# Four sparse graph attention layers: 321 edge chunks in place of 333, and the last four tiles of a layer in two units

**Profiler page.** How to read it: one execution, slowest core, us unless ns; L and a number is a source line. 1 busy time by engine, 2 the same in 40 slices (tenths; PEclk the granted TensorE clock), 3 DMA queues, 4 the chain that set the end, 5 groups by cost and what they waited for, 6 DMA issues and landing times.

```text
span 2705.6 us, 59822 instructions
## 1 busy us (share of the span) xinstructions
PE 1413.3 (52%) x23450; PEld 1301.3 (48%) x23450; DVE 1715.0 (63%) x5458; ACT 989.1 (37%) x2125; POOL 1693.8 (63%) x2145
## 2 busy tenths in 40 slices
PE   0266555444443355456345455626776865456445
PEld 0265544444442254456245445626776764355345
DVE  6978899999996244446234445715665774566456
ACT  5467788888884011122111112201222230112122
POOL 2176665545445777776477777467777726577774
PEclk9999999999999966667566666656555556767676
DMA  8679999999994344344344444334353423435343
GB/s 291 243 286 368 365 385 401 397 401 385 405 402 176 88 118 124 93 128 99 84 123 107 117 111 110 87 75 127 102 134 99 123 55 93 109 97 146 104 128 83
DMA packets 168848, 498.37 MB, mean 184 GB/s; under 512 B 32712, under 2 KB 103616, under 8 KB 151152
## 3 DMA queue, kind: packets, MB, share of 16 engines
q1 hardware_dynamic: 121360, 404.83, 40.8%
q0 software_dynamic: 47200, 89.64, 15.3%
HBM read 450.01 MB, written 44.34 MB: 183 GB/s over the span
## 4 chain that ended last, share of the span: by engine, by line
POOL 47%; issue 18%; DVE 12%; PE 9%; DMA 7%; ACT 6%; SPq 1%; DVEq 0%; ACTq 0%; POOLq 0%
POOL arena L995 43%; DVE arena L1601 6%; ACT arena L1305 4%; DMA owner_dram<-arena 4%; PE AG L1040 3%; DMA arena<-in_adj 2%; PE AG L1177 2%; PE PT L1040 2%; POOL arena L941 2%; POOL arena L961 1%; DVE arena L1836 1%; DMA arena<-table,columns 1%; PE HN L644 1%; DVE stats L592 0%; DVE arena L1575 0%
## 5 line engine op out<-in xcount | busy, mean ns | idle before, releaser
L995 POOL DMA_INDIRECT arena<-table,columns x1332 | 1256.8, 944 | 567.4 <-issue 411.1
L1601 DVE FIND_INDEX8 arena<-ones,arena 128x8 uint32<-128x136 bf16 (+15 forms) x592 | 635.5, 1080 | 0.0
L1177 PE MATMUL AG<-arena 128*128 128x129 f32 (+2 forms) x2664 | 554.4, 379 | 103.0 <-DVE arena L1836 102.1
L1177 PEld LDWEIGHTS AG<-arena 128*128 128x128 f32 x2664 | 495.9, 280 | 113.4 <-DVE arena L1836 113.0
L1305 ACT ACTIVATE arena<-arena 128x896 bf16<-128x896 int32 (+17 forms) x656 | 511.5, 862 | 51.6 <-DMA arena<-in_adj 40.0
L1119 PE MATMUL D<-slot_mask,ident_b 128*128 128x16 bf16 (+3 forms) x252 | 48.7, 193 | 495.4 <-issue 407.7
L1699 DVE TENSOR_TENSOR arena<-PT,arena 128x768 bf16<-128x768 f32 (+10 forms) x81 | 75.1, 927 | 355.5 <-DMA arena<-table,columns 355.5
L961 POOL TENSOR_SCALAR arena<-iota_row,arena 128x128 bf16<-128x128 f32 x333 | 194.3, 601 | 160.8 <-DMA owner_dram<-arena 156.3
L1119 PEld LDWEIGHTS D<-slot_mask,ident_b 128*128 128x128 bf16 x252 | 27.4, 109 | 509.7 <-issue 421.9
L1383 ACT ACTIVATE arena<-arena 128x1536 f32<-128x1536 bf16 (+6 forms) x120 | 166.1, 1387 | 244.9 <-PE AG L1177 244.9
L1040 PE MATMUL AG<-arena 128*128 128x3 bf16 x5960 | 171.2, 167 | 81.5 <-issue 47.4
(11 more groups left out here) (176 smaller groups left out, 2276.4 us busy)
## 6 DMA issues: line engine op xcount, KB each, us to landing
arena<-in_adj SPq DMA_DIRECT2D x128, 2048.0 KB, 11.1
arena<-table,columns POOLq DMA_INDIRECT x1332, 2.6
table<-hs SPq DMA_DIRECT2D x48, 270.0 KB
arena<-turned_dram SPq DMA_DIRECT2D x20, 512.0 KB
arena<-owner_dram SPq DMA_DIRECT2D x20, 512.0 KB
arena<-turned_dram SPq DMA_DIRECT2D x24, 384.0 KB
arena<-owner_dram SPq DMA_DIRECT2D x24, 384.0 KB
arena<-turned_dram SPq DMA_DIRECT2D x24, 320.0 KB
```

The source lines that it names most:

```text
L995: pool.indirect_dma_start(out=rows[0:n, c, :], out_offset=None, in_=tables[l], in_offset=bass.IndirectOffsetOnAxis(ap=columns[0:n, unit.ch ...
L1177: op = nc.tensor.matmul(AG[:, 256 * (t % 4):256 * (t % 4) + wide], turned32[n % 2][:, (c - first) * P:(c - first + 1) * P], rows[:, c, 0:w ...
L1601: op = nc.vector.max_index(where[:, i % 2, r, :], ones[:, 0:8], flags[i % 2][:, places[r]:places[r] + bounds[r + 1] - bounds[r] + 8])
```

**Old kernel.**

| | before |
|---|---|
| median of 3 runs | 2705.72 us (2704.97 to 2707.47) |
| profiled execution, its own time | 2707.06 us |
| span of its profile | 2705.6 us |
| TensorE matmul busy | 1413.3 us (52%) |
| VectorE busy | 1715.0 us (63%) |
| ScalarE busy | 989.1 us (37%) |
| GpSimd busy | 1693.8 us (63%) |

**Computes.**

```python
x: (8192, 128) float32          adj: (8192, 8192) int32, 0 or 1
_w = (1.0 + arange(8192)) ** (-0.5);  _w = _w / _w.mean()
adj = uniform(8192, 8192) < clip(0.000488281 * _w[:, None] * _w[None, :], 0, 1)

def layer(h, adj, W, a):        # layers 0 and 1; layer 2 drops weights under 1e-4, scales
    h = h @ W                   # by the degree and applies elu; layer 3 has 4 heads and elu
    e = leaky_relu((h @ a_src)[:, None] + (h @ a_dst)[None, :])
    e = where(adj > 0, e, NEG_INF)
    return softmax(e, axis=1) @ h

for l in range(4):
    h = maximum(layernorm(x), 0)
    x = x + layer_l(h, adj, W_l, a_l)
```

**Modification.**

`tile_chunks` gives twelve tiles one chunk less: tiles 41 to 45 have 3 in place of 4, tiles 21 to 23 have 4 in place of 5, tile 13 has 5 in place of 6, tile 9 has 6 in place of 7, tile 6 has 7 in place of 8, and the list of the eight heaviest rows has 7 in place of 8. That makes 321 chunks. The list of those rows has now an odd number of chunks and is built in pieces of two, so its last piece has one; the number of pieces stays 4 and 13. The grouping of the last tiles of a layer goes from [60, 61], [62], [63] to [60, 61], [62, 63], which makes 27 units.

```diff
 def tile_chunks(t):
-    for first, chunks in ((46, 3), (24, 4), (14, 5), (10, 6), (7, 7), (5, 8), (4, 9), (3, 10), (2, 12), (1, 15)):
+    for first, chunks in ((41, 3), (21, 4), (13, 5), (9, 6), (6, 7), (5, 8), (4, 9), (3, 10), (2, 12), (1, 15)):
...
-HUB_CHUNKS = (8, 26)
+HUB_CHUNKS = (7, 26)
...
-hub_pieces = [Piece(0, c, HUB_PIECE, c, k) for k, c in enumerate(range(0, HUB_CHUNKS[0], HUB_PIECE))]
-hub_pieces += [Piece(1, c, HUB_PIECE, HUB_CHUNKS[0] + c, len(hub_pieces) + k)
-               for k, c in enumerate(range(0, HUB_CHUNKS[1], HUB_PIECE))]
+HUB_PIECES = [-(-chunks // HUB_PIECE) for chunks in HUB_CHUNKS]
+hub_pieces = [Piece(i, k * HUB_PIECE, min(HUB_PIECE, HUB_CHUNKS[i] - k * HUB_PIECE), i * HUB_CHUNKS[0] + k * HUB_PIECE,
+                    i * HUB_PIECES[0] + k) for i in range(2) for k in range(HUB_PIECES[i])]
...
-GROUPING = [[t] for t in range(8)] + [[t, t + 1] for t in range(8, 24, 2)] + [list(range(t, t + 4)) for t in range(24, 60, 4)] + [[60, 61], [62], [63]]
+GROUPING = [[t] for t in range(8)] + [[t, t + 1] for t in range(8, 24, 2)] + [list(range(t, t + 4)) for t in range(24, 60, 4)] + [[60, 61], [62, 63]]
...
-                    n = HUB_CHUNKS[piece.item] // HUB_PIECE
+                    n = HUB_PIECES[piece.item]
```

**Estimate beforehand.** The prediction took GpSimd's issue of the gathers to set the time in the four layers. Gathers 59, joined tiles 14 and the pass over the adjacency 2 make 75 us, so 2705.7 - 75 = 2631 us, range 2616 to 2648.

**Outcome.** Faster: a run takes 3.8% less time than it did.

| | before | after |
|---|---|---|
| median | 2705.34 us (2704.83 to 2707.47, 4 runs) | 2601.84 us (2599.29 to 2606.21, 4 runs) |
| profiled execution, its own time | 2707.06 us | 2606.21 us |
| span of its profile | 2705.6 us | 2604.5 us |
| gathers issued | 1332 | 1284 |

The ratio is 0.9616 (95% interval 0.9601 to 0.9631): 103.5 us faster, where 75 us were forecast.

The account below looks back on a forecast made before the run.

Parts of the forecast that it names:

- the 48 gathers that are no longer issued: In the four layers, 12 gathers dropped in each shorten the chain by 1.18 to 1.25 us apiece, say 59 us.
- the pass over the adjacency: Filling the first 12 or 13 slices, bound by the DMA engines at 9 tenths; twelve fewer chunks give 2 us.
- the other engines keep up: In the four layers GpSimd's issue of gathers sets the time, so a chunk not gathered saves its whole pitch.
- waits for compute: Saved gathers could turn into waits of GpSimd for compute, which would leave some 2660 us.
- The joined unit: Tiles 62 and 63 joined take a round out of each layer's tail: 2 us last layer, 4 each other, about 14.
- The dense branch: If one tile exceeds the tighter room, the adjacency is read again in each layer: over 3900 us, chance 3%.

**Why the change gave 103.5 us and not 75.**

**The main cause of the gain was named and sized rightly.** It is the 48 gathers that are no longer issued: 56.5 of the 101.1 us between the two traces. The rest is, to within 0.3 us, 20.4 us of waits for sums, 14.6 us at the ends of the layers and 9.9 us in the pass over the adjacency. The forecast said that each of the 48 gathers that are no longer issued shortens the chain by its whole pitch of 1.18 to 1.25 us, 59 us in all. In the trace GpSimd's gathers are busy 1215.0 us for 1256.8 (-41.8) and the gaps between them 396.4 us for 411.1 (-14.7): 56.5 us, or 1.18 us each. With one chunk less for tiles 41 to 45 alone (20 gathers) the kernel ran at 0.9907 of the time before, 25 us faster (21 to 30), 1.26 us for each.

**The step that failed: "the other engines keep up", so no wait of GpSimd for compute was in the sum.** The forecast put at nothing what the change would take off these waits, and the traces showed 20.4 us. The trace before the change has 21.0 us of GpSimd waiting for TensorE's sums, 17.4 us of them in one wait of layer 3. This is a wait for a place and not for the rate. In layer 3 the ring for gathered rows, a buffer that is used over again from its start, holds 70 chunks and the first four units had 71, so the fourth unit waited until the first one, the 34 chunks of the heaviest tile, had been summed. The owners' ring is for one of the two one-hot matrices of each chunk, and TensorE waits for both before a unit's scores. It holds 48 chunks and the first two units had 49, so TensorE stood 27.3 us for the second unit's owners before it could end the first unit's sums. One chunk less in the first unit makes both fit exactly, and the wait of 17.4 us is gone. It also makes the first five units fit the 79 chunks that the ring for rows holds in layer 2, where 3.6 us of waits went. In the whole launch GpSimd's waits for sums went from 21.0 to 0.6 us. With that one chunk taken away alone the kernel ran 27 us faster (23 to 32; ratio 0.9899). In its trace the four gathers and their gaps are 4.2 us less and the waits for sums 20.7 us less. With all the change kept but both rings made one chunk too short the waits came back (22.3 us) and the kernel ran some 19 us slower than the changed one. With only the ring for rows shorter the wait was 7.7 us in layer 3 and TensorE did not wait for owners, so both rings share the gain. What the owners' ring would cost alone wasn't run.

That the waits would shrink could be worked out ahead, from the sizes of the units and of the two rings. The forecast took an average (GpSimd on the chain for the most part, the gathers at a steady pitch late in the layer) for the whole layer, and showed no stretch near its start. It even named waits for compute only as a way in which gain would be lost, where existing waits were gain to be had. The Trainium skill, Perfetto Trace Analysis, section Optimization Strategy, tells the reader to look for gaps on the engine of interest within the regime and for the semaphore behind each. This trace agrees: one gap of 17.4 us on that engine held a sixth of the change's 103.5 us.

**A term that was mis-sized: the pass over the adjacency, ahead of the first gather, 2 us forecast, 8 to 10 us in the traces.** The forecast argued that this pass is bound by the DMA engines, since they are 9 tenths busy. They are at 96% from 250 to 400 us and at 100% from 400 to 600 us, but a busy share isn't a bound: from 600 to 860 us, at 90%, half of the chain of waits is one line of VectorE.

```profile
by line: DVE arena L1601 49.8%; issue 9.4%; ACT arena L1305 9.3%; DMA arena<-in_adj 4.7%; PE AG L1040 4.1%; DMA owner_dram<-arena 2.7%; POOL arena L961 2.1%; DVE arena L1575 1.4%; DVE stats L592 1.4%; DVE arena L1579 1.2%; POOL arena L941 1
```

From 50 to 150 us the DMA engines are busy only 59 to 66% (columns: window, length, busy us and instructions of TensorE, weight loads, VectorE, ScalarE and GpSimd, clock, DMA share, GB/s):

```profile
50.00:100.00 50.00, 3.28 (x12) 2.81 (x12) 49.59 (x172) 23.25 (x64) 2.20 (x6) 1.00 0.66 254
100.00:150.00 50.00, 26.23 (x867) 25.38 (x868) 43.30 (x132) 26.82 (x57) 23.50 (x30) 1.00 0.59 218
```

From 100 to 250 us the chain before the change runs mostly over the building of the heavy tiles' lists:

```profile
by line: PE PT L1040 21.5%; PE AG L1040 14.5%; POOL arena L941 14.4%; issue 14.2%; ACT arena L1305 8.7%; DMA owner_dram<-arena 8.5%; POOL arena L961 5.8%; PE PT L1068 2.2%; PE HN L644 1.5%; DVE arena L1601 1.5%; PE D L1024 1.5%; ACT arena L
```

Fewer chunks there can shorten that. With one chunk less for tiles 6, 9, 13 and 21 to 23 alone the kernel ran 38 us faster (34 to 43), where its 24 gathers are worth 28 to 30, and the first gather started at 855.2 us, against 857.9 to 863.1 us in four kernels that keep those tiles' chunks and 851.7 to 853.4 us in three that have lost all twelve. The means, 861 and 852.6, are 8 us apart. The heavy rows' own chunk gave nothing (863.1). Most of the lead was there when the 23rd list of 65 was started, 5.8 us against 1.4 to 2.7 us in those that keep the chunks. But there is one trace of each kernel, and traces of programs that have built the same lists so far differ by some 3 us. So it is likely, not shown, that the early tiles give most of the 8 us, and how much the five late tiles add isn't settled.

**The joined unit: 14 us forecast, 14.6 us in the traces.** The forecast gave 2 us to the last layer and 4 us to each of the other three, from the 4.26 us between the weightings of the two old units. The waits for the next table fell by 12.3 us in three layers and the end behind the last gather by 2.3 us. With the join alone the kernel ran 14 us faster (10 to 19; ratio 0.9948), with the same 12.3 us less of waits for the table. The sum is right; how it splits over the layers isn't quite: the four ends gave 2.9, 4.8, 4.6 and 2.3 us where 4, 4, 4 and 2 were taken.

**The other side.** The dense branch, which would have made the time over 3900 us, wasn't taken: the tighter room holds for these inputs, and the gathers are all there in the trace.

**The parts add up.** The join alone, the heavy rows' chunk alone, the five late tiles alone and the six early ones alone have ratios that lack 0.0052 + 0.0101 + 0.0093 + 0.0142 = 0.0388 to one. The whole change lacks 0.0384. Each ratio is known to about 0.0016, so the parts account for the whole within their noise.

**What to carry to other kernels.**

Before a size is changed, list the rings and buffers that the size goes through and see which fit is missed by one: here one chunk of 333 was worth 27 us, and the eleven others some 6 us each, (103.5 - 14 - 27) / 11. Read the waits of the bounding engine line by line, the short ones as well, and ask of each whether the change removes it; an engine that is first on the chain on average still waits for others where a large first unit holds the place of later ones. And a pass in which the DMA engines are 9 tenths busy need not be bound by them in every part: read its chain of waits stretch by stretch.

**What the runs showed of the hardware.**

- A gather costs GpSimd nearly the same for few rows as for many. In layer 3 before the change those of 128 rows mostly took 0.94 to 0.96 us, those of 48 rows 0.88 us and those of 16 rows 0.85 us (the numbers of rows are worked out from the kernel), each with 0.30 us behind it. Eight times the rows cost 0.1 us more. The Trainium skill, DMA: Bandwidth & Descriptors, section Latency and other measured facts, has about 1 us for the first byte of a DMA issued by GpSimd, which it puts down to the making of descriptors. The 0.95 us that GpSimd is busy with one gather here are near it.
- TensorE's mean granted clock hardly matters in this kernel. Four executions of the changed kernel had a mean of 0.754, 0.637, 0.623 and 0.624 of full speed and spans of 2604.5, 2602.4, 2597.5 and 2597.7 us: the lower clock wasn't slower. Of seven executions of the kernel before, the three at 0.615 to 0.626 had spans of 2706.2 to 2707.9 us and the four at 0.755 to 0.762 had 2702.9 to 2711.3 us. TensorE isn't the bound of the layers, and the clock was at its full level, 2.4 GHz, in the pass over the adjacency (1.00 in the windows shown above) and fell only behind it, where these means mix stretches at 2.4 and 1.2 GHz.
- TensorE waited for the second unit's owners in each layer before the change, 23.0, 22.7, 14.4 and 27.3 us, and GpSimd's waits for sums were 0, 0, 3.6 and 17.4 us. The ring holds 79 chunks in the first three layers, so there the fifth unit wants the first one's place, 71 gathers or some 89 us behind the layer's first; in layer 3 the fourth wants it, 61 gathers or 76 us behind. So a wait of over 20 us on TensorE held GpSimd up in layer 3 alone, and in the first two layers it cost GpSimd nothing.
